# Grouped-query attention on one core: scores spread over earlier steps, first score blocks in the output banks, output projections in parts, side transposes in the transpose banks

## The chip, the core and the metric

The kernel runs on one core of one Trainium2 chip. The metric is device time in microseconds (us), from launch to end, on that core; lower is better. TensorE (PE) multiplies and transposes; VectorE (DVE), ScalarE (ACT) and GpSimd (POOL) do the rest, and SyncE (SP) issues most of the transfers. The engines run their own streams in program order and meet at semaphores.

## What is computed

The reference is one transformer block in float32: layer norm, causal attention with rotary embedding (4 groups of 4 query heads over one key and value head each), layer norm and residual; then layer norm, RMS norm, a shared expert and 32 routed experts (top 4), layer norm and residual. Only the attention is touched:

```python
B, T, M, D, G, H = x.shape[0], x.shape[1], 512, 128, 4, 4     # x is 4 x 1024 x 512
q = _rope(einsum('bim,ghmd->bghid', x, w_aq)); k = _rope(einsum('bim,gmd->bgid', x, w_ak)); v = einsum('bim,gmd->bgid', x, w_av)
s = einsum('bghid,bgjd->bghij', q * qk_mult, k * qk_mult) - 1e30 * (i < j)
o = einsum('bghij,bgjd->bghid', softmax(s), v)
r = einsum('bghid,ghdm->bim', o, w_ao)
x = x + _layernorm(r)
```

## The kernel before

Attention runs 16 passes, one for each of 4 sequences and 4 groups. A pass works on 8 tiles of 128 tokens. Every product is made of three matmuls (`mm3`, L1025 to L1027) of a high and a low part of each operand.

**First half of a pass.** `project(t, c)` multiplies tile t by the weights of q, k and v (4 chunks c) into one of two slots of the PSUM tile `S` (two banks each). ACT copies the result out (`copy_out`, L903 and L904), POOL multiplies by the sines (`cross`, L411 and L412), DVE by the cosines (`rope_start`, L661 and L663) and adds the two (`rope_end`, L671 and L672, which signals `turned`). PE then turns q and k (`turn_tile`, L1105 and L1108) through the two banks of the PSUM tile `TP`; ACT copies the high part (`hi_tile`), DVE makes the low part (`lo_tile`, L653 and L656). Between the projections PE also finishes the last row of the pass before. POOL meanwhile splits the four chunks of the output weights (`split_out`, L359 and L361).

**Scores.** A unit of work is one row: `scores(k)` makes the (u+1)*128 columns of token tile u = k // 4 and head h = k % 4 in a slot of `S`, with the causal mask added as a small bf16 matmul (L1124). DVE takes the row maximum (`row_max`, L676), ACT the exponential with its sum (`exp`, L911), DVE the reciprocal (`recip`, L684), POOL scales the row in place (`scale`, L429, signals `scaled`). Score rows 0 to 9 stand before the first step, partly between the chunks of the last projection, and the two slots of `S` are handed on in turn (`slot_free`).

**Steps.** Then come the steps (u, j), j <= u, in order. At each, PE transposes block j of the four heads for the next step (`turn_step`, L1050), which for j = 0 needs all four scaled rows of u; then come the score rows that the table `ROWS_AT` puts there; then the output projection of an earlier tile if `RESULT_AT` names one (`out_project`, 12 matmuls into the bank `O[u % 2]`); then `value`, 3 matmuls of the step's block into `O[u % 2]`. ACT casts the transposed block (`hi_step`, L840), DVE makes its low part (`lo_step`, L604), ACT and DVE do the same with the finished tile of outputs (`hi_out`, `lo_out`), and DVE adds the projected result to `racc` (`add_result`, L617), which frees the bank. Rows of u + 1 are made at (u, 0) to (u, 3) for u of 4 and over.

**Side work.** Each pass also normalises two tiles of the next sequence and two of the one before. Its transposes on PE are `x_turn` (through the upper half of `S` slot 1), `h_turn` (through `O[1]`, so it waits for `racc`, L1142) and the router's `logits` (into `O`). SP loads the rows for it when a slot of `slots` is free, and POOL splits the weights of the next pass (`split_next`) between the scalings. `project` of the next pass waits for the last of these splits.

The order of each engine's stream is written out by hand, from these tables.

## Time and profile before

| | us |
|---|---|
| median of 3 runs | 3930.32 (3926.43 to 3937.2) |
| profiled execution, its own time | 3929.81 |
| its span, first to last instruction | 3928.0 |
| the attention passes in it | 62 to 2722 |
| the feed-forward part behind them | 2722 to 3928 |

| engine | busy us | share of the span |
|---|---|---|
| PE | 3432.2 | 87% |
| DVE | 2140.6 | 54% |
| POOL | 1808.0 | 46% |
| ACT | 1620.4 | 41% |

A busy PE is not a PE at its peak: matmuls overlap, so a 128x512 matmul is listed with some 0.4 us though the next one starts 0.23 us behind it. What is read is therefore the idle time ahead of an instruction with what ended it, the granted clock of a stretch (1.00 is 2.4 GHz, 0.50 is 1.2 GHz), and the distance from start to start. A few matmul records are missing from the trace.

### The profile page before, as it was taken

The page shows a single profiled execution, that of the slowest core. Times are in us where ns is not written, and L with a number is a line of the kernel's source. Part 1 is how long each engine was busy: PE and PEld are TensorE (multiplying, and loading weights), DVE is VectorE, ACT ScalarE, POOL GpSimd, SP SyncE. Part 2 cuts the span into 40 slices and gives each one's busy share as a digit, 9 for nine tenths or more (in the row PEclk, how much of TensorE's full clock was granted, in tenths as well). Part 3 has the DMA queues.
Part 4 walks back from the last instruction along what each step waited for, and adds up shares of the span by engine and source line. Part 5 has one row for each costly group of instructions (what it writes and reads, how often), then busy time and mean ns, then how long its engine had stood idle before and what let it go on. Part 6 is the DMA issues. An engine that isn't in the chain of part 4 may idle for free. (4 is left out here: it accounts for less than half of the span.)

```text
span 3928.0 us, 67193 instructions
## 1 busy us (share of the span) xinstructions
PE 3432.2 (87%) x17749; PEld 2818.0 (72%) x17751; DVE 2140.6 (54%) x4432; ACT 1620.4 (41%) x3560; POOL 1808.0 (46%) x2228
## 2 busy tenths in 40 slices
PE   6888888888988888888889888888589899999988
PEld 5677776777767677776767777676478788778866
DVE  5554555545555554555545455555676445444548
ACT  2433434344343434434443343434312355554543
POOL 4444444444444444444444444444442355555547
PEclk9999999999999999999989999999699999999998
DMA  2111102111110211111121110111642488888878
GB/s 94 49 36 36 41 28 89 57 44 36 36 41 28 89 55 44 41 30 44 36 88 56 33 41 30 46 33 46 229 130 82 120 191 197 174 195 185 184 161 278
DMA packets 232208, 338.57 MB, mean 86 GB/s; under 512 B 20848, under 2 KB 106096, under 8 KB 231184
## 3 DMA queue, kind: packets, MB, share of 16 engines
q1 hardware_dynamic: 198672, 244.43, 19.6%
q0 software_dynamic: 33280, 91.02, 11.9%
q8 instruction: 125, 2.05, 0.2%
q14 instruction: 131, 1.07, 0.1%
HBM read 225.00 MB, written 110.38 MB: 85 GB/s over the span
## 5 line engine op out<-in xcount | busy, mean ns | idle before, releaser
L604 DVE TENSOR_TENSOR ptl<-TP,pth 128x512 fp32r<-128x512 f32 x576 | 396.8, 689 | 657.6 <-ACT pth L840 657.4
L840 ACT CAST pth<-TP 128x512 fp32r<-128x512 f32 x576 | 334.3, 583 | 365.0 <-PE TP L1050 362.3
L429 POOL TENSOR_SCALAR prob<-prob,rinv 128x128 f32<-128x128 f32 (+4 forms) x320 | 235.7, 739 | 523.6 <-DVE rinv L684 523.6
L676 DVE TENSOR_REDUCE negmax<-S 128x1 f32<-128x896 f32 (+7 forms) x512 | 377.2, 745 | 93.8 <-PE S L1124 93.6
L911 ACT ACTIVATE prob<-S,negmax 128x128 f32<-128x128 f32 (+4 forms) x320 | 226.3, 709 | 475.4 <-DVE negmax L676 475.4
L1025 PE MATMUL S<-kTh,shared 128*128 128x512 f32 (+3 forms) x768 | 322.8, 420 | 110.0 <-DVE work L663 64.3
L1025 PE MATMUL S<-wph,shared 128*128 128x512 f32 (+1 forms) x1024 | 378.4, 370 | 17.3 <-POOL wpl L361 15.9
L1026 PE MATMUL S<-wpl,shared 128*128 128x512 f32 (+1 forms) x1024 | 355.9, 348 | 0.0
L1027 PE MATMUL S<-wph,shared 128*128 128x512 f32 (+1 forms) x1024 | 354.4, 346 | 0.0
L429 POOL TENSOR_SCALAR work<-work,rinv 128x384 f32<-128x384 f32 (+2 forms) x192 | 153.2, 800 | 391.5 <-DVE rinv L684 391.5
L411 POOL TENSOR_TENSOR work<-work,cst 128x320 f32<-128x320 f32 x128 | 111.7, 873 | 462.2 <-ACT work L904 461.2
L1865 POOL DMA_INDIRECT acc_d<-yb,idy x144 | 229.3, 1592 | 201.8 <-ACT yb L1916 183.9
L1027 PE MATMUL S<-kTh,qTl 128*128 128x512 f32 (+3 forms) x768 | 282.3, 368 | 0.0
L1026 PE MATMUL S<-kTl,shared 128*128 128x512 f32 (+3 forms) x768 | 282.1, 367 | 0.0
L1025 PE MATMUL O<-pth,vh 128*128 128x512 f32 x576 | 270.8, 470 | 6.0 <-DVE ptl L604 5.1
L1050 PE MATMUL TP<-cst,prob 128*128 128x128 f32 x1344 | 211.3, 284 | 72.1 <-POOL prob L429 54.4
L911 ACT ACTIVATE work<-S,negmax 128x384 f32<-128x384 f32 (+2 forms) x192 | 152.5, 795 | 269.9 <-DVE negmax L676 269.9
L1025 PEld LDWEIGHTS S<-kTh,shared 128*128 128x128 f32 x768 | 159.1, 207 | 145.7 <-DVE work L663 51.0
L1050 PE MATMUL TP<-cst,work 128*128 128x128 f32 x960 | 163.3, 298 | 114.0 <-POOL work L429 114.0
L1050 PEld LDWEIGHTS TP<-cst,prob 128*128 128x128 f32 x1344 | 170.3, 146 | 127.7 <-POOL prob L429 71.6
L1243 PE MATMUL S<-weh,hTh 128*128 (+1 forms) x576 | 241.2, 419 | 2.7 <-DVE wel L1957 2.7
L1050 PEld LDWEIGHTS TP<-cst,work 128*128 128x128 f32 x960 | 127.1, 152 | 161.4 <-POOL work L429 134.4
(319 smaller groups left out, 9378.2 us busy)
## 6 DMA issues: line engine op xcount, KB each, us to landing
raww<-in_L_ffn_w_dram SPq DMA_DIRECT2D x95, 512.0 KB, 5.5
stage<-in_L_attn_w_aq_dram SPq DMA_DIRECT2D x68, 256.0 KB, 3.4
stage<-in_L_attn_w_ao_dram SPq DMA_DIRECT2D x64, 256.0 KB, 2.7
slots<-in_L_attn_x_dram SPq DMA_DIRECT2D x64, 256.0 KB, 2.7
xt_d<-slots SPq DMA_DIRECT2D x64, 256.0 KB, 2.9
a<-acc_d SPq DMA_DIRECT2D x64, 256.0 KB, 3.9
shared<-xt_d POOLq DMA_DIRECT2D x6, 2048.0 KB, 11.8
acc_d<-x SPq DMA_DIRECT2D x1, 8448.0 KB, 27.9
```

The source lines that it names most:

```text
L411: nc.gpsimd.tensor_tensor(dst[:, :, 0, :], src[:, :, 1, :], tab, ALU.mult)
L429: nc.gpsimd.tensor_scalar(p, p, rinv[:, k % 8:k % 8 + 1], 1.0, ALU.mult, ALU.mult).then_inc(scaled, 1)
L604: nc.vector.tensor_tensor(ptl[:, n % 2], TP[:, n % 2], pth[:, n % 2].bitcast(F32), ALU.subtract).then_inc(tp_lo, 1)
L676: nc.vector.tensor_reduce(negmax[:, k % 8:k % 8 + 1], S[:, slot_of(("s", k)), 0:(k // H + 1) * P], AX_X, ALU.max, negate=True).then_inc(ma ...
L840: nc.scalar.copy(pth[:, n % 2], TP[:, n % 2]).then_inc(tp_hi, 1)
L911: nc.scalar.activation(probs(u, k % H), S[:, slot_of(("s", k)), 0:w], ACT.Exp, bias=negmax[:, k % 8:k % 8 + 1], accum_out=rsum[:, k % 8:k ...
L1025: mm(out, ah, bh, start=first, stop=False)
L1026: mm(out, ah, bl, start=False, stop=False)
L1027: return mm(out, al, bh, start=False, stop=last)
L1050: ins = nc.tensor.transpose(TP[:, n % 2, h * P:(h + 1) * P], probs(u, h)[:, j * P:(j + 1) * P], ident)
L1243: nc.tensor.matmul(out, ah, bh, start=first, stop=False)
L1865: nc.gpsimd.indirect_dma_start(acc_d[s], bass.IndirectOffsetOnAxis(ap=idy[:, s:s + 1], axis=0), yb[:, s], None, compute_op=ALU.add).then_i ...
```

## The change

The unit of score work becomes a set: all four heads of tile 0 and of tile 1, pairs of heads of tiles 2 and 3, single heads from tile 4 on; 22 sets (`SETS`) in place of 32 rows. One `row_max` and one `recip` serve a set. Sets 0 and 1 are made in the output banks `O`, between projections (behind tiles 3 and 5), with their own semaphores; `S` holds the eight projections and then sets 2 to 21 in turn. For tile 0 the mask of all four heads is one 512-column matmul.

`SCORES_AT` puts the sets at earlier steps: the last set of tile 4 at (2, 2), of tile 5 at (4, 0), of tile 6 at (5, 2), of tile 7 at (6, 2). `exp` of a set follows one step behind its scores on ACT. `RESULT_AT` cuts output projections in pieces by heads: (2, 0, 2) is heads 0 and 1 of tile 2. The transposes of the side work and the router's logits go through the two banks of `TP`, in one numbered sequence `TURNS` with all others, and stand behind `value`; the first of them moves from before the steps to step (1, 0), the second to (3, 0), and SP's loads that wait for them move with them. `turn_tile` stands ahead of the second chunk of a projection instead of the last. POOL's scalings, splits and `cross` are put in a new order, and the first two tiles of the next sequence are read by DVE (`x_stat`) at t of 3 and 5 instead of 4 and 5.

```diff
-FILLS = [("p", t) for t in range(NT - 1)] + [("s", k) for k in range(H - 1)] + [("p", NT - 1)] + [("s", k) for k in range(H - 1, NROW)]
+SETS = [(0, (0, 1, 2, 3)), (1, (0, 1, 2, 3))] + [(u, pair) for u in (2, 3) for pair in ((0, 1), (2, 3))]
+SETS += [(u, (h,)) for u in range(4, NT) for h in range(H)]
+NG = len(SETS)
+APART = {0: P, 1: 2 * P, 2: 512, 3: 512}
+ROW = [H * u + hs[0] for u, hs in SETS]
...
+EARLY = 2
+FILLS = [("p", t) for t in range(NT)] + [("s", k) for k in range(EARLY, NG)]
 FILL_OF = {f: n for n, f in enumerate(FILLS)}
...
-ROWS_AT = {(0, 0): (10, 11), (1, 0): (12, 13), (1, 1): (14,), (2, 0): (15,), (2, 1): (16,), (3, 0): (17,), (3, 1): (18,), (3, 2): (19,)}
-ROWS_AT.update({(u, j): (H * (u + 1) + j,) for u in range(4, NT - 1) for j in range(H)})
-RESULT_AT = {(1, 1): 0, (2, 1): 1, (3, 2): 2, (4, 3): 3, (5, 4): 4, (6, 3): 5}
+SLOT = {f: n % 2 for n, f in enumerate(FILLS)}
 SG = len(FILLS)
-TG = 2 * NT + NSTEP
-SIDE = 6
+SCORES_AT = {(0, 0): (4,), (1, 0): (5,), (1, 1): (6,), (2, 0): (7,), (2, 1): (8,), (2, 2): (9,), (3, 0): (10,), (3, 1): (11,), (3, 3): (12,), (4, 0): (13,),
+             (4, 4): (14,), (5, 0): (15,), (5, 1): (16,), (5, 2): (17,), (5, 5): (18,), (6, 0): (19,), (6, 1): (20,), (6, 2): (21,)}
+RESULT_AT = {(1, 1): (0, 0, 4), (2, 1): (1, 0, 4), (3, 1): (2, 0, 2), (3, 2): (2, 2, 4), (4, 1): (3, 0, 2), (4, 2): (3, 2, 3), (4, 3): (3, 3, 4),
+             (5, 3): (4, 0, 2), (5, 4): (4, 2, 4), (6, 3): (5, 0, 2), (6, 4): (5, 2, 3), (6, 5): (5, 3, 4), (7, 2): (6, 0, 2), (7, 4): (6, 2, 4)}
+SIDE_AT = {(1, 0): ("x", 0), (3, 0): ("x", 1), (5, 1): ("h", 0), (5, 4): ("l", 0), (6, 4): ("h", 1), (6, 6): ("l", 1)}
+TURNS = [(kind, t) for t in range(NT) for kind in "qk"] + [("s", 0)]
+for n, at in enumerate(STEPS):
+    TURNS += [("s", n + 1)] if n + 1 < NSTEP else []
+    TURNS += [SIDE_AT[at]] if at in SIDE_AT else []
+TG = len(TURNS)
+TURN_OF = {e: n for n, e in enumerate(TURNS)}
...
+LATE_TURN = next(e[1] for e in TURNS[TG - NT:] if e[0] == "s" and TURN_OF[e] + NT - TG >= 0)
...
+        def held_scores(k):
+            return S[:, SLOT[("s", k)]] if k >= EARLY else O[:].rearrange("p a m -> p (a m)")
...
-                wait_apart(sp, xp_hi, it * SIDE + 1)
+                wait_apart(sp, tp_hi, it * TG + (NT - TG + TURN_OF[("s", LATE_TURN)] + 1))
...
                 cross(2)
+                cross(3)
                 split_out(0)
-                cross(3)
+                cross(4)
+                x_scale(0)
                 split_out(1)
-                cross(4)
+                cross(5)
+                for k in range(H):
+                    scale(k)
+                cross(6)
                 split_out(2)
-                x_scale(0)
-                cross(5)
+                cross(7)
+                for k in range(H, 2 * H):
+                    scale(k)
+                x_scale(1)
                 split_out(3)
-                x_scale(1)
-                cross(6)
-                scale(0)
-                scale(1)
-                cross(7)
-                for k in range(2, 2 * H):
+                for k in range(2 * H, 3 * H):
                     scale(k)
                 x_low(0)
-                for k in range(2 * H, 3 * H):
+                for k in range(3 * H, 4 * H):
                     scale(k)
                 r_scale(0)
-                for k in range(3 * H, 4 * H):
+                for k in range(4 * H, 5 * H):
                     scale(k)
                 x_low(1)
-                scale(16)
-                scale(17)
                 r_add(0)
-                scale(18)
-                scale(19)
...
-                for t in range(2, NT - 1):
+                for t in range(2, NT):
                     lo_tile(t - 2)
+                    if t in (4, 6):
+                        row_max((t - 4) // 2)
                     rope_start(t)
-                    if t == NT - 2:
-                        row_max(0)
+                    if t in (3, 5):
+                        x_stat(it, (t - 3) // 2)
                     rope_end(t)
                     if t == 2 and before is not None:
                         add_result(before, NT - 1, g == 1)
-                    if t in (4, 5):
-                        x_stat(it, t - 4)
-                lo_tile(NT - 3)
-                row_max(1)
-                recip(0)
+                    if t in (4, 6):
+                        recip((t - 4) // 2)
+                lo_tile(NT - 2)
                 row_max(2)
-                recip(1)
+                lo_tile(NT - 1)
                 row_max(3)
                 recip(2)
...
                 lo_step(it, 0)
-                behind = [9]
+                behind = [3]
...
-                for t in range(2, NT - 1):
+                for t in range(2, NT):
                     hi_tile(t - 2)
                     copy_out(t)
-                    if t == 5:
-                        x_norm(it, 0)
-                exp(0)
-                hi_tile(NT - 3)
-                exp(1)
+                    if t in (4, 6):
+                        exp((t - 4) // 2)
+                hi_tile(NT - 2)
+                x_norm(it, 0)
+                hi_tile(NT - 1)
                 exp(2)
...
                 hi_step(it, 0)
+                behind = [3]
                 for n, (u, j) in enumerate(STEPS):
                     if u == NT - 1:
                         break
+                    if j == u:
+                        for k in behind:
+                            exp(k)
                     hi_step(it, n + 1)
-                    for k in ROWS_AT.get((u, j), ()):
-                        exp(k)
+                    if j < u:
+                        for k in behind:
+                            exp(k)
+                    behind = SCORES_AT.get((u, j), ())
                     if (u, j) == (0, 0):
                         x_norm(it, 1)
-                    if (u, j) == (2, 0):
-                        x_turn(it, 1)
                     if (u, j) in ((2, 1), (5, 0)):
                         r_norm(it, (u - 2) // 3)
                     if (u, j) in ((4, 1), (6, 1)):
                         h_norm(it, (u - 4) // 2)
-                    if (u, j) in ((4, 4), (6, 4)):
-                        h_turn(it, (u - 4) // 2)
-                    if (u, j) in ((5, 5), (6, 6)):
-                        logits(it, u - 5)
+                    if (u, j) in SIDE_AT:
+                        side_turn(it, *SIDE_AT[(u, j)])
...
+            def bank_free(it, turn):
+                n = TURN_OF[turn] - 2
+                if n < 0:
+                    pe.wait_ge(tp_lo, it * LG + (NT + n + 3))
+                elif TURNS[n] in LOW_OF:
+                    pe.wait_ge(tp_lo, it * LG + (NT + LOW_OF[TURNS[n]] + 3))
+                else:
+                    pe.wait_ge(tp_hi, it * TG + (NT + n + 1))
...
-            def out_project(it, u):
-
-                pe.wait_ge(o_split, it * NT + u + 1)
+            def out_project(it, u, start, end):
+
+                if start == 0:
+                    pe.wait_ge(o_split, it * NT + u + 1)
                 if u == 0:
                     pe.wait_ge(stage_free, it * 10 + 12)
-                for h in range(H):
+                for h in range(start, end):
                     at = slice(h * P, (h + 1) * P)
                     ins = mm3(O[:, u % 2], oTh[:, u % 2, at], oTl[:, u % 2, at], woh[:, h], wol[:, h], h == 0, h == H - 1)
-                ins.then_inc(r_done, 1)
+                if end == H:
+                    ins.then_inc(r_done, 1)
...
-                for t in range(2, NT - 1):
+                for t in range(2, NT):
                     for c in range(MC):
-                        if c == MC - 1:
+                        if c == 1:
                             turn_tile(t - 2)
                         project(t, c)
                     if t == 2 and before is not None:
-                        out_project(before, NT - 1)
-                project(NT - 1, 0)
-                scores(0)
-                project(NT - 1, 1)
-                turn_tile(NT - 3)
-                scores(1)
-                project(NT - 1, 2)
+                        out_project(before, NT - 1, 0, H)
+                    if t in (3, 5):
+                        scores((t - 3) // 2)
                 scores(2)
-                project(NT - 1, 3)
+                turn_tile(NT - 2)
                 scores(3)
-                turn_tile(NT - 2)
...
                 turn_tile(NT - 1)
-                scores(9)
                 turn_step(it, 0)
                 for n, (u, j) in enumerate(STEPS):
                     if u == NT - 1:
                         break
-                    if (u, j) == (2, 0):
-                        x_turn(1)
                     turn_step(it, n + 1)
-                    for k in ROWS_AT.get((u, j), ()):
+                    for k in SCORES_AT.get((u, j), ()):
                         scores(k)
                     if (u, j) in RESULT_AT:
-                        out_project(it, RESULT_AT[(u, j)])
-                    if (u, j) in ((4, 4), (6, 4)):
-                        h_turn((u - 4) // 2)
-                    if (u, j) in ((5, 5), (6, 6)):
-                        logits(u - 5)
+                        out_project(it, *RESULT_AT[(u, j)])
                     value(it, n)
+                    if (u, j) in SIDE_AT:
+                        side_turn(*SIDE_AT[(u, j)])
 
```

PE, from the last projection of a pass to the first step. Before, the last rows of projection 6, then projection 7 with single rows of scores between its chunks (`kTh`, `kTl` are the keys, `wph`, `wpl` the weights, `mskb` the mask):

```order
L1025 MATMUL S<-wph,shared 128x256
L1026 MATMUL S<-wpl,shared 128x256
L1027 MATMUL S<-wph,shared 128x256
L1025 MATMUL S<-kTh,shared 128x128
L1026 MATMUL S<-kTl,shared 128x128
L1027 MATMUL S<-kTh,qTl 128x128
L1124 MATMUL S<-mskb,idb 128x128
L1025 MATMUL S<-wph,shared 128x512
```

Changed, behind the whole of projection 7 (rows L1129 and L1132 are the turning of q and k, L1071 the transposes of the first two steps):

```order
L1037 MATMUL S<-wph,shared 128x256
L1035 MATMUL S<-kTh,shared 128x384
...
L1155 MATMUL S<-wide,idb 128x128
L1129 MATMUL TP<-cst,work 128x128 x4
L1132 MATMUL TP<-cst,work 128x128
L1035 MATMUL S<-kTh,shared 128x384
...
L1155 MATMUL S<-wide,idb 128x128
L1129 MATMUL TP<-cst,work 128x128 x4
L1132 MATMUL TP<-cst,work 128x128
L1071 MATMUL TP<-cst,prob 128x128 x8
```

The first score rows no longer stand between the chunks of projection 7; what is left there is the four heads of tile 2, around the two last turnings.

PE, around the end of row 3 of the steps. Before, from the transposes of step (4, 0) to the first scores of tile 5 (512 and 256 columns):

```order
L1050 MATMUL TP<-cst,work 128x128 x4
L1025 MATMUL O<-pth,vh 128x512
L1026 MATMUL O<-ptl,vh 128x512
L1027 MATMUL O<-pth,vl 128x512
L1050 MATMUL TP<-cst,work 128x128 x4
L1025 MATMUL S<-kTh,shared 128x512
L1026 MATMUL S<-kTl,shared 128x512
L1027 MATMUL S<-kTh,qTl 128x512
L1025 MATMUL S<-kTh,shared 128x256
```

Changed, in step (3, 1): scores of tile 5 stand a row of steps earlier, followed by two heads of the output projection of tile 2 and by `value`:

```order
L1071 MATMUL TP<-cst,work 128x128 x4
L1035 MATMUL S<-kTh,shared 128x512
...
L1155 MATMUL S<-wide,idb 128x128
L1035 MATMUL O<-woh,oTh 128x512
L1036 MATMUL O<-wol,oTh 128x512
L1037 MATMUL O<-woh,oTl 128x512
L1035 MATMUL O<-woh,oTh 128x512
L1036 MATMUL O<-wol,oTh 128x512
L1037 MATMUL O<-woh,oTl 128x512
L1035 MATMUL O<-pth,vh 128x512
```

Tile 5's scores moved from row 4 of the steps to row 3, and an output projection that stood whole in one step (12 matmuls) is 6 and 6.

## Rows read from the trace of the kernel before

**Rows 1.** Windows: length, busy (x instructions) of PE, PEld, DVE, ACT, POOL; clock, DMA, GB/s

```profile
368.30:538.00 169.70, 148.56 (x789) 122.33 (x788) 91.92 (x183) 69.50 (x158) 74.54 (x104) 0.93 0.13 38
538.00:2722.00 2184.00, 1904.68 (x10147) 1566.40 (x10145) 1186.39 (x2349) 894.18 (x2033) 965.62 (x1350) 0.93 0.15 46
2722.00:3928.00 1206.00, 1082.81 (x5232) 884.91 (x5231) 661.59 (x1506) 512.60 (x1046) 607.08 (x549) 0.94 0.68 174
```

**Rows 2.** Waits of PE in 368.3 to 538: total us, times, longest

```profile
PE TP L1050 <- POOL work L429: 6.9, 3, 3.0
PE S L1025 <- DVE work L663: 4.0, 1, 4.0
PE TP L1050 <- POOL prob L429: 3.2, 2, 2.9
PE S L1025 <- ACT prob L911: 2.0, 3, 0.9
PE O L1142 <- DVE racc L617: 1.9, 1, 1.9
PE S L1025 <- POOL wpl L361: 1.3, 1, 1.3
PE TP L1050 <- DVE qTl L653: 0.8, 1, 0.8
PE S L1025 <- ACT work L911: 0.8, 2, 0.5
```

**Rows 3.** Timeline at the last two projections: start, duration, engine, line, operands, [idle before]

```profile
406.68 0.70 ACT L904 COPY work<-S 128x640 f32<-128x640 f32 x1
...
407.20 1.55 DVE L672 TENSOR_TENSOR work<-work 128x320 f32<-128x320 f32 x1
...
410.46 0.81 DVE L663 TENSOR_TENSOR work<-S,cst 128x640 f32<-128x640 f32 x1
...
411.42 0.44 PE L1025 MATMUL S<-kTh,shared 128*128 128x128 f32 x1 [3.96 <-DVE work L663]
...
411.90 0.86 POOL L412 TENSOR_TENSOR work<-work,cst 128x320 f32<-128x320 f32 x1
```

**Rows 4.** Timeline: POOL's split beside the row at 407.20, and the same DVE addition later

```profile
407.03 1.38 POOL L361 TENSOR_TENSOR wol<-stage,woh 128x512 fp32r<-128x512 f32 x1
...
413.28 0.48 DVE L672 TENSOR_TENSOR work<-work 128x320 f32<-128x320 f32 x1
```

**Rows 5.** Timeline of two steps of row 3, PE only

```profile
453.83 0.60 PE L1050 MATMUL TP<-cst,prob 128*128 128x128 f32 x4
454.18 0.48 PE L1025 MATMUL S<-kTh,shared 128*128 128x512 f32 x1
...
455.29 0.48 PE L1025 MATMUL O<-pth,vh 128*128 128x512 f32 x1
...
456.06 0.38 PE L1050 MATMUL TP<-cst,prob 128*128 128x128 f32 x2
```

**Rows 6.** Timeline at the end of row 3: last row of tile 4 and the transposes behind it

```profile
457.48 0.23 PE L1124 MATMUL S<-mskb,idb 128*128 128x128 bf16 x1
...
460.35 0.80 DVE L676 TENSOR_REDUCE negmax<-S 128x1 f32<-128x640 f32 x1
...
461.19 0.79 ACT L911 ACTIVATE work<-S,negmax 128x640 f32<-128x640 f32 x1 [2.45 <-DVE negmax L676]
...
462.43 0.80 POOL L429 TENSOR_SCALAR work<-work,rinv 128x640 f32<-128x640 f32 x1 [1.03 <-DVE rinv L684]
```

**Rows 7.** Windows, columns as in rows 1: behind two idle stretches, and an undisturbed one between

```profile
436.50:440.30 3.80, 3.58 (x12) 2.69 (x13) 2.49 (x7) 2.22 (x7) 2.51 (x6) 0.59 0.01 4
440.50:460.80 20.30, 20.30 (x114) 17.00 (x112) 10.99 (x22) 8.88 (x18) 6.29 (x8) 1.00 0.21 65
463.00:468.00 5.00, 4.71 (x20) 4.08 (x21) 2.43 (x4) 1.76 (x3) 3.89 (x11) 0.66 0.02 5
```

**Rows 8.** Timeline: two exponentials of tile 7, on ACT

```profile
514.13 1.11 ACT L911 ACTIVATE prob<-S,negmax 128x1024 f32<-128x1024 f32 x1 [1.95 <-DVE negmax L676]
...
518.46 1.12 ACT L911 ACTIVATE prob<-S,negmax 128x1024 f32<-128x1024 f32 x1 [1.95 <-DVE negmax L676]
```

**Rows 9.** DMA issues: operands, queue, count, KB each, median us to landing

```profile
slots<-r_d SPq DMA_DIRECT2D x32, 256.0 KB, 2.6
```

276 lines of the change are left out of this document (132 added, 144 removed).

## Prediction, made before the changed kernel ran

> **What bounds the kernel now.** I read the windows of the span first. The attention passes take 62 to 2722 us of it; thirteen of them fill 2184.0 us, 168.0 each, and the part behind them, 1206 us, is not touched [rows 1]. In the pass from 368.3 to 538 PE is busy 148.56 of 169.70 us, DVE 91.92, POOL 74.54, ACT 69.50: PE bounds the pass, and no other engine comes near it in sum. So the question is where PE stands still. The list of its waits in that pass adds up to 20.9 us [rows 2]: 10.1 (6.9 + 3.2) ahead of transposes, for scaled rows from POOL; 4.0 for DVE's L663; 2.0 + 0.8 for an exponential that must free a slot of `S`; 1.9 for `racc`; 1.3 for the last weight split; 0.8 for the low part of q. The third view is the clock. Behind two of these waits the granted clock is 0.59 over 3.8 us and 0.66 over 5.0, which is a fall from 2.4 to 1.2 GHz for most of each; in the 20.3 us between, with PE never idle, it is 1.00 [rows 7]. The first stretch loses 3.8 x 0.41 = 1.6 us, the second 5.0 x 0.34 = 1.7. The whole pass at 0.93 lies 0.07 x 169.7 = 11.9 us below full clock, a good part of it under idle time; four stretches of some 1.6 on work make 6, my estimate, with 4 to 8 as its bounds. Waits and slow stretches together are 20.9 + 6 = 26.9 us, so a pass with neither would take 168.0 - 26.9 = 141.1.
>
> **Transition to the steps.** Before, the first scores wait 3.96 us because DVE reads projection 6 late: its additions L672 end at 408.75, after the side statistics comes L663 at 410.46 [rows 3]. Changed, set 2 takes that slot behind the whole of projection 7, 24 matmuls later, so the 4.0 goes, and with ten single rows gone from here the 3.6 of small waits goes too (2.0 + 0.8 + 0.8) [rows 2]. What is late next is the turning of tile 7. From the end of projection 7: 1.0 for ACT's copies (0.70 of it L904), two POOL products of 0.86, two DVE additions of 0.48 to 1.55 each [rows 3, 4], that is 3.7 to 5.8; then DVE's low part of tile 6, PE's turning, ACT's cast and DVE's low part of tile 7, an estimate of 2.4 more before the first transposes (0.35 for PE [rows 5] and three times the 0.70 of L904). That is 6.1 to 8.2, and PE has two score pairs and two turnings to put into it, 3.3 us by the pieces of rows 5. Rest idle: 2.8 to 4.9. I take 3.7, as the additions meet only short scalings on POOL, not a split. The additions show what is at stake: 1.55 us beside POOL's L361 of 1.38, 0.48 without it [rows 3, 4]. The Trainium skill (SBUF — State Buffer, Who interferes with whom) says that a VectorE instruction with two SBUF inputs and a GpSimd instruction that reads SBUF exclude each other for their whole length; by that rule the four scalings behind `cross(7)` could hold each addition up. The two rows just named agree with it, and the place would then cost the 4.9, another 1.2 a pass.
>
> **Row ends.** At the end of row 3 the last scores of tile 4 end at 457.7, its maximum starts at 460.35, the exponential at 461.19, POOL's scaling at 462.43 and ends at 463.23: 5.5 us [rows 6]. Only two steps stand in between. Changed, the last set of each tile comes four steps ahead, three for tile 6. A step with scores of tile 4 is 2.23 us from transposes to transposes (453.83 to 456.06), 0.77 of it `value` and 1.11 scores [rows 5]; a step with a part of a projection is 1.9 to 2.7 by the same pieces. So tile 4 has about 10 us, tiles 5, 6 and 7 some 7 to 7.5. All are above 5.5, and 2.6 of that 5.5 was the maximum waiting for its turn. The 10.1 goes; 0.5 is kept for chance meetings with a split or with the eight small operations of `norm_scale` on POOL. Cover gone, it would be up to 5.
>
> **Banks and splits.** `h_turn` no longer waits for `racc`: 1.9 goes. The side transposes now sit between two others in `TP`, so the next transposes wait for the previous low part, which is 1.9 us old after scores and `value`: nothing. The last split waits for row 31, whose scores are a step earlier: 1.3 becomes 0.3.
>
> **What it adds.** (a) The second part of projection 6 stands at (7, 4) behind a chunk of projection 1, and DVE waits for it in `add_result` with L663 and the next low part queued behind; 0.5, between 0 and 1. (b) The first side transposes move to (1, 0), and DVE's `r_stat` in the same step waits for a load that SP starts only then: 2.6 us to landing [rows 9], and some 0.9 of statistics. Behind it on DVE stand the reciprocal of set 5, the low part of (2, 0), a maximum and `add_result(0)`. PE meanwhile has 0.35 + 1.1 + 3.1 (12 matmuls at a third of `value`) + 0.8, and 1.5 of the next step, 6.8 us of its own. I put 0.3, 0 to 2. (c) The exponential comes a step later, with the same two slots: by the durations of rows 8 and 5 a slot is free 0.1 to 0.2 us before it is wanted in rows 5 and 6; 0.7 for the few times that it isn't, 0 to 2. (d) Merged maxima and reciprocals save DVE and ACT instructions, 20 a pass, beside PE's work: 0. The 512-column mask replaces four of 128: 0. Loads and weights: same count, 0.
>
> **Clock.** The waits above 2 us go, and with them the falls behind them. The transition keeps 3.7 us of idle time in pieces of 0.4 to 1.6: I keep one stretch, 1.5.
>
> **The sum.** 141.1 + 3.7 + 0.5 + 0.3 + 0.5 + 0.3 + 0.7 + 1.5 = 148.6 a pass, 19.4 less. The first pass has all these places too: 16 x 19.4 = 310. The profiled execution's span of 3928.0 becomes 3618, its own time 3929.8 some 3620; the median of the runs, 3930.3, is the same within 1 us. Ends: with 2.8 at the transition and nothing else, 143.9, so 16 x 24.1 = 386 less: 3544. With 4.9, 5, 1.3, 1, 2, 2 and 5 of clock, 162.3: 91 less, 3839.
>
> **Rivals.**
> - *Everything goes* (0.10): only the transition is left, 3520 to 3570. For it: no engine but PE is over 55% busy. Against: four waits in a chain of four engines.
> - *The row ends half stay* (0.22): POOL is queued, the last scaling of a row standing behind a split (1.9) or `norm_scale` (3.5), and the waits for scaled rows only shrink to 5, with a fall of the clock behind each that is over 2 us, 3 more. 141.1 + 5 + 3 and 7.0 of my other terms make 156.1: 3739. Against: at 462.43 POOL had stood idle 1.03 waiting for the reciprocal [rows 6]; it was not behind.
> - *The clock swings at the short waits* (0.10): in the transition PE stops four times for 0.4 to 1.6 us, and a second slow stretch of 1.6 us follows in every pass: 16 x 1.6 = 26, 3646, inside my own range. The Trainium skill (TensorE: Matmul & The Clock Gate, A second HAM failure mode: psum-queue depth-cycling) tells of a kernel whose many short pauses between groups of matmuls made the clock go back and forth. Before, waits of up to 0.9 stand in the same place [rows 2], but right behind the one of 4.0, so that the trace doesn't tell what they do alone.
> - *Slower: the slot of `S` becomes the bound* (0.04). Before, exponentials of tile 7 start 4.3 us apart (514.13 and 518.46) though PE's step is some 2.7 (2.23 with more columns) [rows 5, 8]: maximum, exponential, cast, low part, reciprocal and next maximum run in series through DVE and ACT. If PE had to keep that pace at the 16 sets of tiles 4 to 7, at 1.3 each, that is 20.8, the clock stays at 6, and a pass is 141.1 + 20.8 + 6 + 5.3 = 173.2: 4013. It decides from 1.0 us a set, where 16 + 6 + 5.3 eat the 26.9. Against: the exponential now starts behind a cast with its maximum already there, which takes the cast and the low part out of the series; what is left is a maximum (0.80 for 640 columns, so some 1.2), an exponential with its sum (1.3) and a reciprocal, 2.7.
> - *Nothing comes of it*: 0.01.
>
> **How the numbers follow.** Likeliest, 3570 to 3680, is 0.53 with the clock rival's 0.10 beside it in the same span; the others are 0.10, 0.22, 0.04 slower, 0.01 for no change. The range of 3550 to 3740 takes the likeliest, half of *everything goes* and nearly half of *half stay*: 0.8. About 0.3% (12 us) is what a measurement of this kernel can tell from no change. Faster 0.95, same 0.01, slower 0.04.
>
> **What would show it.** Right: in a pass, waits of PE for scaled rows under 1 us in sum (10.1 now), none for `racc`, waits for low parts of q and for L663 near projection 7 of 3 to 4 us, a granted clock of 0.97 or more where it was 0.93, passes of 147 to 150. Wrong: waits of `scores` for an exponential at many steps (the slot), of transposes for POOL (its queue), of `value` for a low part behind `r_stat`, or a clock still at 0.93. The sum falls if PE's matmuls themselves take other times than before, on which all of it rests.

## The result, and the profile after

The changed kernel takes 3454.19 us, median of 4 runs (3445.87 to 3464.53), against 3928.38 (3916.37 to 3937.2) for the kernel before in the same runs: ratio 0.8796, 95% interval 0.8762 to 0.883. The sign is as forecast, the size is not: 474 us less, where 310 were forecast, and the time lies 96 us under the low end of the range. The profiled execution has a span of 3444.1 us, 483.9 less than the 3928.0 of before; this is the difference that the ledger below takes apart.

The page of the changed kernel, first part, and the row of the granted clock in 40 slices:

```profile
PE 3242.5 (94%) x17685; PEld 2696.3 (78%) x17703; DVE 2088.4 (61%) x4115; ACT 1606.2 (47%) x3560; POOL 1815.7 (53%) x2228
...
PEclk9999999999999999999999999968999999999999
```

Windows of the changed kernel, columns as in [rows 1]: one pass, twelve and a third further passes, and the feed-forward part:

```profile
312.20:451.70 139.50, 135.64 (x777) 113.59 (x777) 87.80 (x162) 67.86 (x157) 75.02 (x104) 0.99 0.16 46
451.70:2176.30 1724.60, 1684.25 (x9736) 1413.47 (x9748) 1100.39 (x2013) 846.35 (x1961) 932.75 (x1296) 1.00 0.18 56
2237.50:3444.10 1206.60, 1084.23 (x5249) 886.14 (x5248) 662.93 (x1506) 514.19 (x1048) 609.96 (x550) 0.94 0.68 174
```

The last part is as long as before (1206.6 against 1206 in [rows 1]), so all that is seen of the gain comes from the 16 passes. From one first copy of an output tile to that of the next pass (L867, before L845) is 139.1 us on average of 15, before 169.5: 30.4 a pass. The granted clock is 0.99 to 1.00 where it was 0.93. The work itself takes the same time: a step with scores of tile 4 is 2.23 us from transposes to transposes, as it was in [rows 5]:

```profile
385.94 0.60 PE L1071 MATMUL TP<-cst,work 128*128 128x128 f32 x4
...
388.17 0.60 PE L1071 MATMUL TP<-cst,work 128*128 128x128 f32 x4
```

The waits of TensorE in the pass from 312.2 to 451.7 (total us, times, longest), where [rows 2] had eight rows and more with 20.9 us:

```profile
PE TP L1071 <- DVE qTl L680: 1.4, 1, 1.4
PE TP L1129 <- DVE qTl L680: 1.0, 2, 0.8
PE O L1035 <- DVE racc L644: 0.9, 1, 0.9
PE S L1035 <- DVE work L690: 0.4, 1, 0.4
```

That is 3.7 us, and the third row is in no other pass. No transposes wait for POOL, no scores for an exponential. The timeline shows why at a row end: the last scaling of tile 4, and the first transposes that read it, 5.7 us behind its end (390.59 + 0.80 to 397.12), where in [rows 6] they waited for it:

```profile
390.59 0.80 POOL L456 TENSOR_SCALAR prob<-prob,rinv 128x640 f32<-128x640 f32 x1 [3.41 <-DVE rinv L721]
...
397.12 0.49 PE L1071 MATMUL TP<-cst,work 128*128 128x128 f32 x3
```

And the transition of the same pass, which answers to [rows 3, 4]:

```profile
355.90 0.82 DVE L698 TENSOR_TENSOR work<-work 128x320 f32<-128x320 f32 x1 [1.04 <-POOL work L438]
...
356.47 1.40 POOL L387 TENSOR_TENSOR wol<-stage,woh 128x512 fp32r<-128x512 f32 x1
...
356.65 1.57 DVE L699 TENSOR_TENSOR work<-work 128x320 f32<-128x320 f32 x1
...
360.50 2.39 POOL L456 TENSOR_SCALAR prob<-prob,rinv 128x256 f32<-128x256 f32 x4
360.62 0.69 DVE L698 TENSOR_TENSOR work<-work 128x320 f32<-128x320 f32 x1 [0.62 <-POOL work L438]
...
361.24 0.48 DVE L699 TENSOR_TENSOR work<-work 128x320 f32<-128x320 f32 x1
...
362.46 0.63 PE L1129 MATMUL TP<-cst,work 128*128 128x128 f32 x4 [0.82 <-DVE qTl L680]
```

The additions for tile 6 run beside a split of POOL and take 0.82 and 1.57; those for tile 7, beside four scalings, take 0.69 and 0.48. The turning of tile 7 comes last, as forecast: TensorE waits 0.82 until the low part of tile 6 is read out of the bank, and then 1.4 for that of tile 7.

**Where the clock was lost before.** A view I had not asked for, the window of the kernel before right behind its wait of 4.0 us [rows 3]:

```profile
411.40:416.50 5.10, 5.08 (x20) 4.74 (x21) 1.72 (x4) 1.21 (x4) 1.36 (x2) 0.50 0.01 3
```

TensorE is busy in 5.08 of 5.10 us, and all of it at 1.2 GHz: 2.5 us lost behind this wait alone, against 1.6 and 1.7 in the two windows of [rows 7] from which I made my price. All stretches at 1.2 GHz of this pass (368.3 to 538), and the four waits behind which the later ones lie:

```profile
409.90:416.70 6.80, 5.28 (x21) 4.92 (x22) 3.29 (x9) 1.21 (x4) 2.53 (x5) 0.50 0.01 2
437.10:440.40 3.30, 3.30 (x11) 2.40 (x10) 1.89 (x6) 1.72 (x5) 2.34 (x5) 0.51 0.02 5
464.40:467.80 3.40, 3.40 (x14) 2.94 (x12) 2.23 (x4) 1.41 (x3) 2.55 (x7) 0.51 0.02 5
481.50:484.80 3.30, 3.30 (x15) 2.91 (x14) 0.87 (x2) 1.76 (x3) 2.62 (x4) 0.50 0.00 0
501.90:508.70 6.80, 6.80 (x25) 5.87 (x25) 2.08 (x3) 1.94 (x4) 5.61 (x12) 0.51 0.03 8
```

```profile
436.72 0.75 PE L1050 MATMUL TP<-cst,work 128*128 128x128 f32 x4 [1.77 <-POOL work L429]
463.29 0.66 PE L1050 MATMUL TP<-cst,work 128*128 128x128 f32 x4 [2.11 <-POOL work L429]
481.09 0.75 PE L1050 MATMUL TP<-cst,prob 128*128 128x128 f32 x4 [2.85 <-POOL prob L429]
501.86 1.02 PE L1050 MATMUL TP<-cst,work 128*128 128x128 f32 x4 [3.05 <-POOL work L429]
```

There are five stretches and not four, and two of them are twice as long as the others: 23.6 us, with TensorE busy in 22.1 of them, so up to 11.0 lost in this pass. Added up over the attention passes, the trace's clock records give 348 us at 1.2 GHz before (21.8 a pass, so up to 10.9 lost) and 17 after. Behind the waits of about 3.0 and 4.0 us at two of the five places the clock falls in all 16 passes, behind the one of 1.8 at the first row end in ten of them, and behind the one of 1.9 for `racc` in none.

### The profile page after: what moved, and what is told of

Same layout as the page of the kernel before. It is cut to its first block and busy times, and to the rows that moved or that the text cites. A ratio compares the mean times of both kernels' runs of the same rounds, so it can differ in the third digit from the quotient of the medians.

```text
span 3444.1 us, 65601 instructions
## 1 busy us (share of the span) xinstructions
PE 3242.5 (94%) x17685; PEld 2696.3 (78%) x17703; DVE 2088.4 (61%) x4115; ACT 1606.2 (47%) x3560; POOL 1815.7 (53%) x2228
## 5 line engine op out<-in xcount | busy, mean ns | idle before, releaser
L456 POOL TENSOR_SCALAR prob<-prob,rinv 128x128 f32<-128x128 f32 (+5 forms) x336 | 249.4, 751 | 157.7 <-DVE rinv L721 157.6
L709 DVE TENSOR_REDUCE negmax<-S 128x1 f32<-128x640 f32 (+5 forms) x320 | 330.2, 1032 | 3.1 <-PE S L1155 1.0
L1035 PE MATMUL S<-kTh,shared 128*128 128x512 f32 (+3 forms) x640 | 258.5, 404 | 5.9 <-DVE work L690 5.9
L1071 PE MATMUL TP<-cst,prob 128*128 128x128 f32 x1360 | 215.6, 276 | 26.1 <-DVE qTl L680 21.1
L1974 DVE TENSOR_TENSOR aTl<-TP,aTh 128x256 fp32r<-128x256 f32 x145 | 61.6, 425 | 292.1 <-ACT aTh L1912 291.5
L1264 POOL DMA_INDIRECT xg<-h_d,idx x146 | 164.9, 1130 | 137.0 <-DVE hTl L1969 118.0
L1249 PE MATMUL S<-weh,hTl 128*128 (+1 forms) x576 | 228.5, 397 | 0.0
L1248 PE MATMUL S<-wel,hTh 128*128 (+1 forms) x576 | 228.3, 396 | 0.0
L1037 PE MATMUL O<-pth,vl 128*128 128x512 f32 x576 | 227.4, 395 | 0.0
L1036 PE MATMUL O<-ptl,vh 128*128 128x512 f32 x576 | 225.5, 391 | 0.0
L456 POOL TENSOR_SCALAR work<-work,rinv 128x512 f32<-128x512 f32 (+2 forms) x176 | 146.8, 840 | 139.8 <-DVE rinv L721 139.7
```

Of the source, the lines that this page charges most:

```text
L456: nc.gpsimd.tensor_scalar(p, p, rinv[:, k % 8:k % 8 + 1], 1.0, ALU.mult, ALU.mult).then_inc(scaled, 1)
L709: nc.vector.tensor_reduce(negmax[:, at:at + len(hs)], src[:, :, 0:(u + 1) * P], AX_X, ALU.max, negate=True).then_inc(max_ready, 1)
L1035: mm(out, ah, bh, start=first, stop=False)
L1036: mm(out, ah, bl, start=False, stop=False)
L1037: return mm(out, al, bh, start=False, stop=last)
L1071: ins = nc.tensor.transpose(TP[:, TURN_OF[("s", n)] % 2, h * P:(h + 1) * P], probs(u, h)[:, j * P:(j + 1) * P], ident)
```

## The experiments

Fourteen kernels ran. Each is read by the same ledger, a table of where its time goes: the span of its profiled execution less 3444.1; the listed waits of TensorE in its attention passes less the 46.5 of the changed kernel; how many more waits than 55; and the time at 1.2 GHz there. "Rest" is the span's difference less the waits less 0.25 us for each additional wait, a figure that the first lag experiment gives. Half of the added time at 1.2 GHz is the most that the clock can have cost, since part of it lies under idle time. The span is that of one execution, and the changed kernel's was its fastest (3445.87 where the median is 3454.19), so rows that differ by 10 us or so say nothing.

| kernel | median us | span | waits | number | rest | at 1.2 GHz |
|---|---|---|---|---|---|---|
| changed | 3454.19 | 0 | 0 | 0 | | 17 |
| five short waits a pass | 3585.40 | +136.6 | +117.2 | +79 | 0 | 17 |
| two short waits, five times | 3733.63 | +288.8 | +241.3 | +169 | 5 | 41 |
| five longer waits | 3779.47 | +337.2 | +217.6 | +79 | 100 | 236 |
| five waits longer still | 3943.36 | +498.8 | +318.6 | +79 | 160 | 406 |
| late sets | 3630.22 | +189.1 | +122.3 | +76 | 48 | 116 |
| no early sets | 3549.74 | +102.0 | +56.2 | +28 | 39 | 123 |
| both of these | 3736.71 | +284.6 | +175.7 | +101 | 84 | 229 |
| both, whole projections | 3708.50 | +257.6 | +176.6 | +124 | 50 | 178 |
| whole projections | 3475.94 | +28.8 | +16.6 | +50 | 0 | 27 |
| split moved | 3466.89 | +17.7 | +3.8 | -4 | 15 | 61 |
| statistics later | 3450.82 | +8.9 | -0.9 | -1 | 10 | 38 |
| turning at the last chunk | 3450.66 | -1.4 | -0.8 | 0 | -1 | 21 |
| before, split and statistics moved | 3878.50 | +433.2 | +262.0 | +184 | 125 | 290 |
| before, statistics moved | 3913.71 | +468.3 | +288.3 | +187 | 133 | 324 |
| before | 3928.38 | +483.9 | +295.8 | +184 | 142 | 348 |

### What a wait costs

Theory A: a wait costs its listed time, and a longer one costs TensorE's clock as well, so that the clock was worth more than the 6 us a pass of the prediction. Rivals: only idle time counts; or the clock has one small price; or short waits cost it too. First, waits put into the changed kernel.

```diff
                     value(it, n)
+                    if j == u and 1 <= u <= 5:
+                        pe.wait_ge(o_split, it * NT + u + 1)
```

> The changed kernel with one wait added: behind the last value product of tiles 1 to 5 TensorE waits until VectorE has written the low part of that output tile, five places a pass. Nothing else is changed and no instruction is added. I estimate 1.6 us from the end of the product to that signal (a copy of 0.70 and a subtraction of 0.80 with their latencies), so 8 us of idle time a pass. Theory A (short waits leave the clock alone, and only longer ones pull it down): 16 x 8 = 128 us, 3582, mean granted clock of the pass 0.98 or more. Rival E (short waits pull the clock down too): another 1.7 us behind each, 136 us more, 3718.

Measured 3585.40 (ratio 0.9125, 0.9108 to 0.9141), clock 0.979 against 0.978. The row in the list of waits of TensorE:

```profile
PE TP L1071 <- DVE oTl L636: 118.4, 80, 2.5
```

80 waits of 1.48 us add 136.6 to the span: 118.4 less 1.2 by which the others shrank, and 0.25 us more for each that no row lists. The clock doesn't move: A (3582) holds, E (3718) is out. Then the same with a reduction behind the low part:

```diff
                     if j == u:
                         lo_out(it, u)
+                    if j == u and 1 <= u <= 5:
+                        nc.vector.tensor_reduce(lagt[:], cst[:, 0:1152], AX_X, ALU.max).then_inc(lagged, 1)
...
+                        pe.wait_ge(lagged, it * 5 + u)
```

> The same five waits, made longer: VectorE reduces 1152 columns into an unused number behind the low part (about 1.3 us), and TensorE waits for that. Idle time 2.9 us at each place, 14.4 a pass, 230 us. Theory A: each wait is now long enough for the clock to fall behind it, 1.4 to 1.7 us more at each, 112 to 136 us: 3796 to 3820, mean granted clock of a pass 0.93 to 0.95. Rival B (the clock is worth what the prediction gave it, 1.2 us a place at most): 3750 to 3780. Rival C (idle time alone): 3684, and the step from the short waits to the long ones is the added 1.3 us, 104 us, and nothing more.

Measured 3779.47 (0.9606, 0.9582 to 0.963): 17 below A's lower end (3796), and just inside B's range (3750 to 3780). Waits and window of its attention passes:

```profile
PE TP L1075 <- DVE lagt L792: 219.0, 80, 3.3
```

```profile
62.00:2574.00 2512.00, 2244.40 (x12298) 1855.54 (x12312) 1511.44 (x2634) 1090.40 (x2497) 1195.21 (x1657) 0.95 0.16 49
```

A wait of 2.74 us costs 0.25 unlisted and 1.25 of clock (100 / 80). "Idle time alone" (3684) falls, by 95 us. For waits of this length the clock's price is B's, the prediction's own (1.2 a place at most), and not A's 1.4 to 1.7; B's sum had no unlisted time, of which there is 20 us here, so that part of the hit is luck. With two reductions:

> The changed kernel with the five added waits a pass longer still: two reductions of 1.34 us each behind the low part in place of one. The waits should be listed with some 4.1 us (2.74 with one reduction), about as long as the wait of 3.96 before the change's first scores, which I priced at 1.6 us of clock. With one reduction each of the 80 waits cost 2.74 + 0.23 idle and 1.25 of clock. Theory A2 (a wait of 4 us takes two slow stretches' worth, as the 6.8 us that lie at 1.2 GHz behind that place before, so 2.2 to 3.2 us of clock): 80 x (4.1 + 0.23 + 2.7) = 562, 4016. Rival B2 (each wait has the same price whatever its length): 80 x (4.1 + 0.23 + 1.25) = 446, 3900.

Measured 3943.36, 1.0033 of the kernel before (1.0022 to 1.0043). Its waits and window:

```profile
PE TP L1076 <- DVE lagt L793: 320.5, 80, 4.9
```

```profile
62.00:2736.00 2674.00, 2305.41 (x12292) 1906.87 (x12305) 1614.17 (x2712) 1089.71 (x2497) 1190.58 (x1657) 0.92 0.15 46
```

80 waits of 4.0 us, 2.0 us of clock each (160 / 80). Both forecasts missed, A2's (4016) by 73 us, B2's (3900) by 43; the price grows with the wait, but less than I wrote. Last, a second short wait near each short one:

```diff
                     turn_step(it, n + 1)
+                    if j == 1 and 2 <= u <= 6:
+                        pe.wait_ge(tp_lo, it * LG + (NT + LOW_OF[("s", n + 1)] + 1 + 2))
```

> The changed kernel with the five waits of the first lag experiment (1.48 us each, no fall of the clock, 3585 us) and a second short wait soon behind each: in step (u+1, 1), u from 1 to 5, TensorE waits behind its transposes until VectorE has written their low part. No instruction is added. The second wait should be listed with 1.5 to 1.9 us, two to three steps' work behind the first. Theory A3 (each wait counts alone, and one under 2 us costs nothing on the clock): 80 x (1.7 + 0.23) = 154 us above 3585, 3739, slow stretches in the attention part as few as in the changed kernel, 5. Rival E2 (short waits near each other pull the clock down, as the kernels without early sets and with the split moved suggest): a slow stretch for most pairs, 1.5 us each, 3800 to 3860.

Measured 3733.63 (0.9501, 0.9481 to 0.952). The rows of the first and of most of the second waits:

```profile
PE TP L1071 <- DVE oTl L636: 117.6, 80, 2.1
PE S L1035 <- DVE ptl L631: 81.3, 52, 1.7
```

148 more us in the median, of which the list names 124; rest 5. Theory A3 (3739) stands, E2 (3800 to 3860) falls: pairs of waits of 1.5 us, two or three steps' work apart, bring hardly a fall. Of the twelve stretches at 1.2 GHz in this kernel, nine lie at the transition, where nothing was added (three of five in the changed kernel).

### The parts of the change

**Late sets.** `SCORES_AT` as the rows stood, and with it GpSimd's scalings, splits and side work in an order that follows; the cut shows the table alone:

```diff
-SCORES_AT = {(0, 0): (4,), (1, 0): (5,), (1, 1): (6,), (2, 0): (7,), (2, 1): (8,), (2, 2): (9,), ...
+SCORES_AT = {(0, 0): (4,), (1, 0): (5,), (2, 1): (6,), (3, 0): (7,), (3, 1): (8,), (3, 2): (9,)}
+SCORES_AT.update({(u, j): (H * u - 6 + j,) for u in range(4, NT - 1) for j in range(H)})
```

> The changed kernel (3454 us) with one part undone: the sets of tiles 4 to 7 are made at the steps at which the rows stood before (the last of tile 4 at (3, 2), then four per row of steps), and GpSimd's scalings follow that order. Everything else stays: early sets, half projections, turns through the transpose banks. Before, the waits for scaled rows at the row ends were 10.1 us a pass. Theory A (waits cost their listed time and, behind each longer one, about 1.7 us more of work at 1.2 GHz, four such places): 10.1 + 6.8 = 16.9 a pass, 16 times, 270 us, so about 3725, with a mean granted clock of 0.95 or less in a pass. Rival B (the clock is worth the 6 us of all places that the prediction gave it, of which these are two thirds, 4): 14.1 a pass, 226 us, 3680. Rival C (only the idle time counts): 162 us, 3616, with the clock unchanged.

Measured 3630.22 (0.9228, 0.921 to 0.9245), 176 slower. None of the three numbers: the waits that come back are smaller than the 10.1 a pass on which all rested. The rows:

```profile
PE TP L1073 <- POOL prob L456: 88.6, 32, 3.1
...
PE TP L1073 <- POOL work L456: 5.6, 16, 0.4
```

5.9 us a pass for scaled rows; the rest of the 10.1 must have gone with parts of the change that this kernel keeps, merged sets or POOL's order in the first half, and no run says which. The mechanism holds: 122.3 of waits, 19 for their number, and 48 left for the clock, 1.5 for each of the 32 long ones. C, "only idle", gave the nearest total (162) by luck: its idle time was too large and its clock nothing.

**No early sets.** `EARLY = 0`, and the four first sets behind projection 7, with their maxima, exponentials, reciprocals and scalings behind it too (cut):

```diff
-                    if t in (3, 5):
-                        scores((t - 3) // 2)
-                scores(2)
+                scores(0)
                 turn_tile(NT - 2)
-                scores(3)
+                scores(1)
                 turn_tile(NT - 1)
+                scores(2)
+                scores(3)
                 turn_step(it, 0)
```

> The changed kernel with sets 0 and 1 no longer made in the output banks between projections, but in the slots of S behind projection 7, ahead of sets 2 and 3, with the maxima, exponentials, reciprocals and scalings of sets 0 and 1 behind it too. Theory A: the first transposes wait for the chain maximum, exponentials, reciprocal, four scalings of tile 0 besides the turning of tile 7; TensorE has four sets of scores to put beside it. Another 1 to 3 us of idle time a pass, 2.8 now, and a slow stretch of the clock (1.6) where a single wait gets over 2 us: 16 x 1 to 16 x 4.6, 3470 to 3528. Rival F (early sets carry the transition: without them it is as before, the 7.6 us that the prediction took off): 3575. Rival G (they carry nothing, the turning of tile 7 ends last anyway): within 8 us of 3454.

Measured 3549.74 (0.9025, 0.9009 to 0.9042), 96 slower, 22 above A's upper end and 25 below F; G is out.

```profile
PE TP L1125 <- DVE qTl L678: 48.9, 32, 2.8
PE TP L1069 <- POOL prob L456: 35.2, 16, 2.6
```

The idle time is a little above A's bounds (56 us, 3.5 a pass, where I gave 1 to 3), and so is the clock (39 us, 2.4 a pass) above the one stretch of 1.6 that I allowed. **Both undone:**

> Both undone: the sets of tiles 4 to 7 at the late steps, and no early sets. Theory A (the two places lie apart, so their prices add): 176 us for the late sets and what the kernel without early sets loses alone, within 15 us. Rival H (a stretch at 1.2 GHz in one place makes the other end sooner or later: the waits overlap): more than 25 us off that sum.

Measured 3736.71: 282.5 above the changed kernel, where 176 and 95.6 make 271.6. The prices add within the 15 us.

**Whole projections.** Alone, `RESULT_AT` with one step for each tile:

```diff
+RESULT_AT = {(1, 1): (0, 0, 4), (2, 1): (1, 0, 4), (3, 2): (2, 0, 4), (4, 3): (3, 0, 4), (5, 4): (4, 0, 4), (6, 3): (5, 0, 4), (7, 3): (6, 0, 4)}
```

> The changed kernel with the output projections whole again, each at one step ((3, 2), (4, 3), (5, 4), (6, 3), (7, 3)), so that (4, 1), (4, 2), (5, 3), (6, 4), (6, 5) are bare steps of four transposes and a value product. Theory A: the chain from the transposes over ACT's cast and DVE's low part (some 1.9 us) shows in each bare step, where TensorE has 1.1 us of its own: 0.8 us of idle time five times a pass, no fall of the clock at waits this short: 64 us slower, 3520. Rival D (the pieces do not matter, as the ring of banks lets TensorE run ahead): within 10 us of 3454. Rival E (many short waits make the clock fall as well): 64 us and 1.7 us for each of two or more stretches a pass, above 3570.

Measured 3475.94 (0.8844, 0.8827 to 0.8862): 22 slower, all its executions (3472 to 3483) above all of the changed kernel's (3446 to 3465), between D (3464) and A (3520). Bare steps wait, but 0.3 us each where I wrote 0.8, and three a pass where I wrote five:

```profile
PE O L1034 <- DVE ptl L630: 10.6, 31, 0.4
...
PE TP L1070 <- DVE ptl L630: 5.0, 15, 0.3
```

Together with the two other parts undone:

> Three parts undone at once: late sets, no early sets (3737 us together) and whole output projections (22 us alone). Theory A (prices add): 3759, within 12. Rival (the slow stretches overlap, or the shorter steps in front of a row end make its wait longer, each with a fall of the clock): more than 20 us off, more likely above, 3780 to 3830. What then is left to the kernel before, some 170 us, lies in its first scores ahead of projection 7, in the waits for racc and in the single rows.

Measured 3708.50 (0.9451, 0.9433 to 0.9469): 50 below what addition gives, and faster than without whole projections (3736.71). The rival is right that it is more than 20 us off, and had the other sign as likelier. The listed waits are the same (222.2 and 223.1 us); the time at 1.2 GHz is not (229 and 178), as the windows say:

```profile
62.00:2522.00 2460.00, 2235.10 (x12289) 1847.31 (x12305) 1397.12 (x2550) 1092.45 (x2493) 1170.23 (x1655) 0.95 0.16 50
```

```profile
62.00:2495.00 2433.00, 2209.72 (x12282) 1827.67 (x12297) 1391.96 (x2548) 1088.86 (x2489) 1169.83 (x1654) 0.96 0.16 50
```

So the same idle time in other places has another price on the clock; what decides it is not shown. The kernel with the statistics moved, below, shows that it isn't the waits alone: its listed waits are those of the changed kernel (45.6 and 46.5 us), yet the clock falls at the transition in eight passes of 16, where it did in three.

**Split moved** from in front of `cross(7)` to behind the scalings of tile 1:

```diff
                 cross(6)
-                split_out(2)
                 cross(7)
                 for k in range(H, 2 * H):
                     scale(k)
                 x_scale(1)
+                split_out(2)
                 split_out(3)
```

> The changed kernel with one weight split of GpSimd moved from in front of cross(7) to behind the scalings of tile 1. In the changed kernel that split (1.40 us) runs beside VectorE's additions for tile 6, one of which takes 1.58 instead of some 0.5, while the additions for tile 7, beside short scalings, take 0.55 each. If the turning of tile 7 ends last at the transition and hangs on cross(7) and the additions: up to 1 us a pass less, 3438 to 3450. If it hangs on ACT's copies of projection 7 and the products behind them, no change: within 5 us of 3454. If the split, now beside the additions for tile 7, holds them up (the Trainium skill, SBUF — State Buffer, Who interferes with whom, says that the two exclude each other): 1 us a pass more, 3470.

Measured 3466.89 (0.8818, 0.8806 to 0.883). That interval overlaps the changed kernel's, so "13 slower" is not settled; "up to 16 faster" is out. The number is nearest to the third expectation (3470), but not by its cause: the split now stands behind the additions for tile 7, and they take 0.69 and 0.48 as before. Timeline of the place, and the window behind it:

```profile
358.27 0.49 DVE L698 TENSOR_TENSOR work<-work 128x320 f32<-128x320 f32 x1 [1.04 <-POOL work L438]
358.68 0.48 DVE L699 TENSOR_TENSOR work<-work 128x320 f32<-128x320 f32 x1
...
360.22 0.70 ACT L921 COPY work<-S 128x640 f32<-128x640 f32 x1
...
363.00 0.69 DVE L698 TENSOR_TENSOR work<-work 128x320 f32<-128x320 f32 x1 [1.03 <-POOL work L438]
...
363.61 0.48 DVE L699 TENSOR_TENSOR work<-work 128x320 f32<-128x320 f32 x1
...
364.84 0.63 PE L1129 MATMUL TP<-cst,work 128*128 128x128 f32 x4 [1.24 <-DVE qTl L680]
```

```profile
366.00:370.50 4.50, 3.54 (x13) 2.93 (x14) 2.79 (x7) 3.73 (x13) 4.16 (x6) 0.62 0.00 0
```

Without the split beside them the additions for tile 6 take 0.49 and 0.48 (0.82 and 1.57 with it). But the end hangs on tile 7: from ACT's copy of projection 7 to the turning it is 4.62 us (360.22 to 364.84), and in the changed kernel it was 4.61 (357.85 to 362.46). TensorE now waits 1.24 in one piece, ahead of tile 7's turning, where it waited 0.21 ahead of tile 6's and 0.82 ahead of tile 7's. The clock falls there in 14 passes of 16 (61 us at 1.2 GHz in all, against 17).

**Statistics later**, `r_stat(0)` from (1, 0) to (2, 0), and **turning at the last chunk** (`c == MC - 1` for `c == 1` ahead of `turn_tile`):

> The changed kernel with the side statistics of step (1, 0), for which VectorE waits up to 3.8 us for a load, moved to (2, 0), where the data has landed. The trace of the changed kernel lists the value product of (2, 0) waiting for racc behind it once in the attention part, 0.9 us. Theory A (hidden in every other pass): within 5 us of 3454. Rival (the delay on VectorE is handed on through maxima and exponentials without being listed there): 0.5 to 1 us a pass less, 3438 to 3446.

> The changed kernel with the turning of a tile back ahead of the last chunk of a projection, where it stood before. The low parts then come two chunks, 3 us, later in each projection, the last of them (tile 5) just ahead of the transition. Theory A (nothing on the path hangs on it but the turning of tile 6, which then waits for the bank a little longer): 0 to 0.5 us a pass, 3454 to 3462. Rival (VectorE's order puts those low parts ahead of the reads that free the slots of S, so that each projection waits): up to 1 us at each of six projections, 96 us, with clock falls more.

Measured 3450.82 (0.8785, 0.8772 to 0.8797) and 3450.66 (0.8797, 0.8777 to 0.8818): both no different from 3454.19. Neither place costs anything that these runs can tell.

### The kernel before

What nothing had undone was its wait of 4.0 us in front of the first scores. Two kernels shorten that wait in the kernel before itself. Both move VectorE's `x_stat(1)` and GpSimd's `x_scale(1)` behind the projections; the first moves a split as well.

```diff
                 cross(5)
-                split_out(3)
-                x_scale(1)
                 cross(6)
...
                     scale(k)
+                x_scale(1)
+                split_out(3)
                 x_low(0)
```

> The kernel before (3930 us) with two works moved away from the place where it waits 4.0 us in front of its first scores: VectorE's side statistics of the second tile and GpSimd's scaling of it go behind the projections, and the last weight split of that stretch goes behind the scalings of tile 1. Nothing of the change is in it. The statistics are some 0.9 us on VectorE ahead of the read that frees the slot of S, the addition held by the split is 1.1 longer than an undisturbed one, so the wait of 4.0 should shrink to 2.0 or less. Theory A (a wait of 4 us carries some 3.4 us of clock, one of 2 us at most 1.6): 2.0 idle and 1.8 of clock, 3.8 a pass, 61 us: 3869. Rival C (idle time alone): 32 us, 3898. Rival I (the wait only moves behind projection 7, to the turning of the last tile): within 12 us of 3930.

> The same with the split left where it was: only the side statistics of the second tile and their scaling are moved. If the statistics are what holds the read up, the wait of 4.0 shrinks by 0.9 (3.1 left, still long enough for the clock to fall as far): 16 x 0.9 = 14 us, 3916, or up to 30 if the stretch at 1.2 GHz shortens with it. If the split is what holds it: no change, and the gain comes only with both moved.

Measured 3878.50 (0.9874, 0.9855 to 0.9892) and 3913.71 (0.9957, 0.994 to 0.9974), so 50 and 15 us less. The wait in each, the first kernel ahead, against 4.0 [rows 2]:

```profile
PE S L1026 <- DVE work L663: 28.1, 16, 1.8
```

```profile
PE S L1026 <- DVE work L663: 50.5, 16, 3.2
```

From 4.0 to 1.8 and 3.2. The list as a whole falls by 33.8 us with both moved, the span by 50.7; the time at 1.2 GHz falls from 348 to 290. So 17 us, 1.1 a pass, are the clock's at this one place, where A wrote 1.8; A's 3869 missed by 10. "Idle alone" (3898) and "it only moves" are out. The statistics, with their scaling, make 0.8 of the wait, as expected for the second kernel (3916), the split 1.4.

## Why the prediction was wrong, step by step

The sign, the places and most terms held; the sum was 174 us too small on the spans (310 against 484). In the ledger's columns:

| term, 16 passes | forecast | measured |
|---|---|---|
| listed waits that go | (20.9 - 6.0) x 16 = 238 | 296 |
| clock | (6 - 1.5) x 16 = 72 | 142 |
| unlisted, 0.25 for each of 184 waits | 0 | 46 |

All three were short, by 58, 70 and 46 us, and no one of them makes the miss: with the clock alone put right the forecast would be some 3550. The last two lines are less certain than their sum of 188, as the 0.25 was measured in the changed kernel and is carried over to the kernel before.

**The step that failed most is the clock**: "four stretches of some 1.6 on work make 6, my estimate, with 4 to 8 as its bounds". It was mis-sized, with the right mechanism. The mean clock of [rows 1] gave 11.9 a pass, and I cut it to 6 since "a good part" should lie under idle time. Little of it does: half of 348 us is 174 in 16 passes, 10.9 each, and what the ledger leaves for the clock is 142 more than in the changed kernel, 8.9 a pass, above my upper bound. My two windows [rows 7] stand behind waits of 1.77 and 2.11 us, whose stretches are the short ones, and I applied their price to the waits of 3.05 and 3.96, whose stretches are twice as long; the fifth stretch I left out. Windows at the other places were one view away. The lag experiments (0, 1.25 and 2.0 us for 1.48, 2.74 and 4.0) and the shortened wait in the kernel before show that the price grows with the wait. My bound of 8 was not carried into the range either: with it the low end is 3512, still above the result.

**The time that no row lists** was put at nothing: 0.25 us for each wait that goes.

**The floor of 141.1** fell with these two; a pass takes 139.1 with waits in it. It was also taken from 168.0, an average whose last pass is cut short; from first copy to first copy a pass took 169.5. As the forecast is a difference, this changes the floor and the "passes of 147 to 150", not the 310.

**Transition, 3.7 (2.8 to 4.9)**: 2.8 in the list (0.4, 1.0, 1.4), the low bound. The low bound was right since the additions for tile 7 took 1.17 and not twice 1.55. The rule of the Trainium skill (SBUF — State Buffer, Who interferes with whom) by which the four scalings could hold them up gave 4.9. A split beside them does hold the additions (1.57 against 0.48), as it says; four scalings that ran for 2.39 us let both through in 0.69 and 0.48.

**Row ends, 0.5 (up to 5)**: nothing is listed, with 5.7 us in hand at tile 4. **Banks and splits, 0.3**: nothing; the rows for `racc` at L1142 and for the splits are gone. **(a)** nothing. **(b) 0.3 (0 to 2)**: the mechanism occurs, since VectorE stands 3.77 us before the statistics, but TensorE notices in one pass of 16, 0.9 us:

```profile
377.13 0.69 DVE L660 BATCH_NORM_STATS2 st<-slots 128x6 f32<-128x512 f32 x1 [3.77 <-DMA slots<-r_d]
...
380.17 0.47 PE L1035 MATMUL O<-pth,vh 128*128 128x512 f32 x1 [0.93 <-DVE racc L644]
```

**(c) 0.7 (0 to 2)**: nothing; no scores wait for an exponential. My small terms, 2.3 a pass together, were each kept above zero for safety, and with the transition they make 50 of the 58 us: 6.0 a pass was to stay, and 2.9 did on average. The other 8 are due to the pass that I read, with waits of 20.9 us where the mean is 21.4. The clock term left, 1.5, was 17 us at 1.2 GHz in all passes, at most 0.5.

**Rivals.** *Everything goes* is what happened to the waits, but 3520 to 3570 stood on the same floor of 141.1. *Half stay*, *slot of S* and *nothing* did not occur. *The clock swings at the short waits*: the list of short waits is as forecast and the clock is 1.00, and pairs of waits of 1.5 us left it alone. The changed kernel is close to it, though: in the kernel with the split moved, one wait of 1.24 and one of 1.38 at the transition bring a fall in most passes. The page named there (the Trainium skill, TensorE: Matmul & The Clock Gate, A second HAM failure mode: psum-queue depth-cycling) tells of a clock that goes back and forth at small pauses; at the transition the traces agree in part, as behind its waits of at most 1.4 us the clock falls in three passes of the changed kernel, in eight with the statistics later and in 14 with the split moved. At 1.6 or so each this costs 5 us in the changed kernel, not the rival's 26.

**What each part gave.** Late sets 176 us, early sets 96, both 282; half projections 22 on top of the changed kernel, but -28 where the other two parts are undone. 220 us remain between the kernel before and the one with three parts undone. More than half of the wait in front of the first scores (2.2 of 4.0) is worth 50 of them; for the other half, the single rows and the waits for `racc`, I have rows of the list only, and no run.

## What to carry to other kernels

Price a wait of TensorE at its listed time and a quarter of a microsecond, and add what the granted clock takes behind it. In these kernels that was nothing for waits of 1.5, 1.3 to 1.5 us for 2.7 and 2.0 for 4.0, and up to 3.4 behind single waits of 3.0 in the kernel before. So ask for a window of the granted clock behind each long wait, the longest first, before anything else. Where a mean clock and a count of places give different prices, take one from each place, not a discount by feeling. Small costs that no row shows are as likely zero: they widen a range, and don't belong in the sum.
